# Resident second weights of the experts, read through a register on TensorE

### What is the reference?

```python
def _attn(xn):                       # 16 heads of 8 channels, 256 x 256 scores each
    q = xn @ Wq + bq
    k = (xn @ Wk + bk) @ Wl + bl
    v = (xn @ Wv + bv) @ Wl + bl
    return softmax(q k^T / sqrt(8)) v @ Wo + bo

def _moe_forward(x, gate_w, gate_b, w1, b1, w2, b2, ln_g, ln_b):
    logits = (x @ gate_w + gate_b) / TEMP
    topk_vals, topk_idx = jax.lax.top_k(logits, 2)           # 2 of 8 experts for each token
    ...
    h = jnp.einsum('bsd,edf->bsef', x, w1) + b1              # 128 -> 512
    h = jax.nn.gelu(h, approximate=False)
    expert_out = jnp.einsum('bsef,efd->bsed', h, w2) + b2    # 512 -> 128
    out = jnp.einsum('bse,bsed->bsd', gate_probs, expert_out)
    ...                                                      # layer norm of out with ln_g, ln_b

xn = _layernorm(x)
x = x + _attn(xn) + _moe_forward(xn)
```

### What does the change do?

The second weights of all eight experts are loaded once into `w2_all`. `down` reads the tile's expert number into a register of TensorE and addresses `w2_all` with it. The DRAM record `wrec` now holds first weights and both biases (322 KB), and a tile loads it in one transfer. In the half of a block with the maxima, `load_num` now follows the first tile's `after_tile`. To make room, five working tiles of the routing and the transposed tokens now lie in buffers that later stages use (`yg`, `fin`), and GpSimd's gathers for blocks 1 and 2 wait for the last of those uses.

```diff
-W2, B1, B2, REC = 0, FF, FF + FC, FF + FC + D
+B1, B2, REC = FF, FF + FC, FF + FC + D
...
-        w1_buf, rec_buf = sb("w1_buf", [P, WB, FF]), sb("rec_buf", [P, WB, REC])
+        w_buf = sb("w_buf", [P, WB, REC])
+        w2_all = sb("w2_all", [P, E, FC, D])
...
                 expert = sp.value_load(te[0:1, q:q + 1], min_val=0, max_val=E - 1)
-                sp.dma_start(w1_buf[:, q % WB, :], w1[bass.ds(expert, 1), :, :].rearrange("e d f -> d (e f)")
-                             ).then_inc(w_loaded[q % WB], 16)
-                sp.dma_start(rec_buf[:, q % WB, :], wrec[bass.ds(expert, 1), :, :].rearrange("e p r -> p (e r)")
+                sp.dma_start(w_buf[:, q % WB, :], wrec[bass.ds(expert, 1), :, :].rearrange("e p r -> p (e r)")
                              ).then_inc(w_loaded[q % WB], 16)
...
-                load_num(b - 1)
                 if b >= LAST:
+                    load_num(b - 1)
                     return
                 for i in range(1, STEPS):
                     for side in range(2):
...
                     if i <= len(qs) - 1:
                         after_tile(qs[i - 1])
+                    if i == 1:
+                        load_num(b - 1)
...
-            def store_record(e):
-                act.dma_start(wrec[e, :, W2:B1].rearrange("p (c d) -> p c d", c=FC),
-                              w2[e].rearrange("(c p) d -> p c d", p=P)).then_inc(wrec_stored, 16)
...
+            act.dma_start(wrec[:, :, 0:B1], w1).then_inc(wrec_stored, 16)
             for e in range(E):
-                store_record(e)
+                act.dma_start(w2_all[:, e, :, :], w2[e].rearrange("(c p) d -> p c d", p=P)).then_inc(w2_in, 16)
...
             def down(q, b_free):
                 pe.wait_ge(gelu_done, FC * q + FC)
+                if q == 0:
+                    pe.wait_ge(w2_in, 16 * E)
+                expert = pe.value_load(te[0:1, q:q + 1], min_val=0, max_val=E - 1)
                 pe.wait_ge(*b_free)
                 for u in range(2):
                     for c in range(FC):
                         last = nc.tensor.matmul(b_ps[:, u * P:(u + 1) * P], h[:, q % 2, c, u * P:(u + 1) * P],
-                                                rec_buf[:, q % WB, W2 + c * P:W2 + (c + 1) * P],
+                                                w2_all[:, bass.ds(expert, 1), c, :].rearrange("p e d -> p (e d)"),
                                                 start=c == 0, stop=c == FC - 1)
```

More of the change, by code:

```diff
@@ L187, in build @@
         vare, rstd, nmr = sb("vare", [P, 4, T]), sb("rstd", [P, 4, T]), sb("nmr", [P, 4, T])
-        xTf = sb("xTf", [P, 2, BLK])
         xT = sb("xT", [P, 2, BLK], F32R)
@@ L202, in build @@
         gates = sb("gates", [P, NT, 2])
-        eq, wt = sb("eq", [P, NMAX, E]), sb("wt", [P, NMAX, E])
         wm = sb("wm", [P, NMAX])
-        sel0, sel1 = sb("sel0", [P, NMAX, E]), sb("sel1", [P, NMAX, E])
-        run = [sb(f"run{i}", [P, PAD + NMAX, E]) for i in range(2)]
         above = sb("above", [P, E, KMAX])
@@ L210, in build @@
         ahead = sb("ahead", [P, E, E])
-        upto = sb("upto", [P, max(TILES), E])
         te_f = sb("te_f", [P, max(TILES)])
@@ L226, in build @@
         fin = sb("fin", [P, FINS, T, D])
+        xTf = yg[:, 1, :, :, :].rearrange("p (a t) k d -> p a (t k d)", a=2)
+        eq, wt, sel0, sel1 = (yg[:, 2, i, :, :].rearrange("p k (n e) -> p (k n) e", e=E) for i in range(T))
+        run = [fin[:, i, :, :].rearrange("p t (n e) -> p (t n) e", e=E)[:, 0:PAD + NMAX, :] for i in (1, 2)]
+        upto = fin[:, 3:5, :, :].rearrange("p c t (n e) -> p (c t n) e", e=E)
         s_ps = ps("s_ps", [P, 2, 2, BLK])
@@ L253, in build @@
         cleared = [sem(f"cleared{i}") for i in range(2)]
+        w2_in = sem("w2_in")
         sent = [sem(f"sent{g}") for g in range(NG)]
@@ L284, in build @@
         W_FIRST, W_SMALL = 16 * 9, 16 * 7
-        WREC_DMAS = 16 * (E + 2)
+        WREC_DMAS = 16 * 3
         STRIPS = 16 * 8
@@ L528, in gather @@
                     pool.wait_ge(mix_step, (c - YG) * MIX + 2)
+                if c == 1:
+                    pool.wait_ge(logits_ready, NB)
+                if c == 2:
+                    pool.wait_ge(dest_ready, NG)
                 for t in range(T):
@@ L668, in gelu @@
             def gelu(q):
-                act.wait_ge(w_loaded[q % WB], 32 * (q // WB + 1))
+                act.wait_ge(w_loaded[q % WB], 16 * (q // WB + 1))
                 if q >= 2:
@@ L675, in gelu @@
                     nc.scalar.activation(h[:, q % 2, c, :], c_ps[:, c // 2, c % 2 * TS:(c % 2 + 1) * TS], ACT.Gelu,
-                                         bias=rec_buf[:, q % WB, B1 + c:B1 + c + 1]).then_inc(gelu_done, 1)
+                                         bias=w_buf[:, q % WB, B1 + c:B1 + c + 1]).then_inc(gelu_done, 1)
             def softmax_exp(b, n):
@@ L968, in take_y @@
                 nc.vector.tensor_tensor(ysb[:, q % YB, :, :], b_ps[:, 0:TS].rearrange("p (u d) -> p u d", u=2),
-                                        rec_buf[:, q % WB, B2:REC].unsqueeze(1).broadcast_to((P, 2, D)),
+                                        w_buf[:, q % WB, B2:REC].unsqueeze(1).broadcast_to((P, 2, D)),
                                         ALU.add).then_inc(y_done, 1)
@@ L1373, in up @@
                 pe.wait_ge(xgT_ready, q + 1)
-                pe.wait_ge(w_loaded[q % WB], 32 * (q // WB + 1))
+                pe.wait_ge(w_loaded[q % WB], 16 * (q // WB + 1))
                 for c in range(FC):
@@ L1380, in up @@
                         pe.wait_ge(gelu_done, FC * (q - 1) + c + 2)
-                    last = nc.tensor.matmul(c_ps[:, c // 2, c % 2 * TS:(c % 2 + 1) * TS], w1_buf[:, q % WB, c * P:(c + 1) * P],
+                    last = nc.tensor.matmul(c_ps[:, c // 2, c % 2 * TS:(c % 2 + 1) * TS], w_buf[:, q % WB, c * P:(c + 1) * P],
                                             xgT[:, q % 2, :], start=True, stop=True)
```

### What did one profiled run look like?

The page is one execution under the profiler, slowest core; times in us unless marked ns, Lnnn a source line. Parts: engine busy times, 40 slices in busy tenths (PEclk is TensorE's granted clock), DMA queues, the critical chain, the costliest instruction groups (busy, mean ns, idle before and its releaser), DMA issues.

```text
span 1004.4 us, 19505 instructions
## 1 busy us (share of the span) xinstructions
PE 842.6 (84%) x7149; PEld 602.8 (60%) x7149; DVE 633.1 (63%) x1254; ACT 484.5 (48%) x779; POOL 362.4 (36%) x368
## 2 busy tenths in 40 slices
PE   5578898798988789899898998989899898776776
PEld 4454675657757466675756666576676757433333
DVE  7765657656576545646565563746567778676673
ACT  3315465355553536556364653737456463333332
POOL 3471200066372104745114010105427076642423
PEclk9557899989897899999899998999999999675557
DMA  7867675956647467694856748377674957243221
GB/s 278 195 199 253 192 220 177 280 186 177 177 142 212 145 164 214 182 266 146 239 185 185 197 136 238 124 205 224 184 219 137 251 198 203 63 137 64 69 54 38
DMA packets 121022, 179.66 MB, mean 179 GB/s; under 512 B 21360, under 2 KB 61936, under 8 KB 120928
## 3 DMA queue, kind: packets, MB, share of 16 engines
q1 hardware_dynamic: 91568, 127.40, 42.8%
q10 hardware_dynamic: 21168, 34.24, 12.9%
q0 software_dynamic: 8192, 16.79, 5.8%
HBM read 115.06 MB, written 65.36 MB: 180 GB/s over the span
## 4 chain that ended last, share of the span: by engine, by line
PE 59%; DVE 21%; issue 11%; DMA 4%; POOL 2%; SPq 2%; ACT 1%; ACTq 0%; POOLq 0%; DVEq 0%
PE c_ps L1381 15%; PE ab_ps L1391 14%; PE ab_ps L1348 8%; DVE mx L954 7%; PE s_ps L1335 3%; PE s_ps L1313 3%; PE ab_ps L1195 2%; DVE o_sb L976 2%; POOL xs_dram L519 2%; PE ab_ps L1358 2%; PE c_ps L1313 2%; PE ab_ps L1197 2%; PE ab_ps L1196 2%; PE ab_ps L1302 1%; DVE ysb L968 1%
## 5 line engine op out<-in xcount | busy, mean ns | idle before, releaser
L682 ACT ACTIVATE prob<-s_ps 128x1024 f32<-128x1024 f32 x256 | 253.4, 1024 | 191.7 <-PE s_ps L1335 191.7
L954 DVE TENSOR_REDUCE mx<-s_ps 128x4 f32<-128x1024 f32 x146 | 171.3, 1217 | 96.7 <-PE s_ps L1313 96.6
L675 ACT ACTIVATE h<-c_ps,rec_buf 128x256 f32<-128x256 f32 x340 | 137.1, 471 | 186.1 <-PE c_ps L1381 185.8
L1381 PE MATMUL c_ps<-xgT,w_buf 128*128 128x256 f32 x680 | 182.7, 416 | 43.9 <-issue 33.6
L1391 PE MATMUL ab_ps<-rec_buf,h 128*128 128x128 f32 x1360 | 177.0, 286 | 10.2 <-DVE mT L962 8.5
L1391 PEld LDWEIGHTS ab_ps<-rec_buf,h 128*128 128x128 f32 x1360 | 167.2, 201 | 16.0 <-issue 12.5
L1381 PEld LDWEIGHTS c_ps<-xgT,w_buf 128*128 128x128 f32 x680 | 134.4, 208 | 68.8 <-issue 38.2
L1348 PE MATMUL ab_ps<-prob,V 128*16 128x256 f32 x2048 | 156.4, 430 | 2.9
L543 POOL TENSOR_TENSOR num<-num,rden 128x512 f32<-128x512 f32 x15 | 19.1, 1275 | 372.2 <-DMA rden<-r_dram 336.1
L954 DVE TENSOR_REDUCE mx<-c_ps 128x4 f32<-128x1024 f32 x110 | 134.3, 1221 | 16.5 <-PE c_ps L1313 15.7
L519 POOL DMA_INDIRECT xs_dram<-xn,dest x128 | 123.8, 967 | 47.0 <-issue 37.3
(11 more groups left out here) (166 smaller groups left out, 858.5 us busy)
## 6 DMA issues: line engine op xcount, KB each, us to landing
rec_buf<-wrec SPq DMA_DIRECT2D x85, 322.0 KB
w_buf<-in_w SPq DMA_DIRECT2D x85, 256.0 KB
q_dram<-q_hl SPq DMA_DIRECT2D x48, 256.0 KB
k_dram<-k_hl SPq DMA_DIRECT2D x48, 256.0 KB
Qs<-q_dram ACTq DMA_DIRECT2D x60, 192.0 KB
Ks<-k_dram ACTq DMA_DIRECT2D x60, 192.0 KB
xg<-xs_dram SPq DMA_DIRECT2D x85, 128.0 KB, 5.2
y_dram<-ysb SPq DMA_DIRECT2D x85, 128.0 KB, 5.6
```

The lines of the kernel that those rows point to most:

```text
L675: nc.scalar.activation(h[:, q % 2, c, :], c_ps[:, c // 2, c % 2 * TS:(c % 2 + 1) * TS], ACT.Gelu, bias=rec_buf[:, q % WB, B1 + c:B1 + c + ...
L682: nc.scalar.activation(prob[:, n % PSLOTS], s_ps[:, n % 2], ACT.Exp, scale=SCALE).then_inc(exp_done, 1)
L954: nc.vector.tensor_reduce(mx[:, 2 * s:2 * s + 2, 4 * g + j:4 * g + j + 2].rearrange("p u j -> p j u"), banks.rearrange("p j (u k) -> p j u ...
L1381: last = nc.tensor.matmul(c_ps[:, c // 2, c % 2 * TS:(c % 2 + 1) * TS], w1_buf[:, q % WB, c * P:(c + 1) * P], xgT[:, q % 2, :], start=True ...
```

### What were the times without the change?

| | before |
|---|---|
| device time, median of 3 | 1008.11 us |
| the profiled execution: its time, its span | 1006.24 us, 1004.4 us |
| TensorE matmul (PE) busy | 842.6 us, 84% |
| VectorE (DVE) busy | 633.1 us, 63% |
| ScalarE (ACT) busy | 484.5 us, 48% |
| GpSimd (POOL) busy | 362.4 us, 36% |
| DMA moved | 179.66 MB, 179 GB/s |
| chain that ended last | PE 59%, DVE 21%, issue 11%, DMA 4% |
| `up` (L1381), `down` (L1391) in that chain | 15%, 14% |

### Did it help?

The kernel now needs 4.5% less time.

The kernel went from a median of 1010.97 us (four runs, 1005.07 to 1016.66) to 973.71 us (four runs, 962.97 to 979.68). The ratio is 0.9554, with a 95% interval of 0.9439 to 0.9668; it leaves out the executions that a slower state of the chip had disturbed (of the changed kernel's four the two longest, 978.81 and 979.68 us), and so is not the ratio of the medians, which is 0.963.

The account below looks back on a forecast made before the run. TensorE was taken to bound the kernel while the experts' tiles run, except one wait per block. 1008 - 54 (stop) + 35 (register read) + 2 (start) = 991 us; predicted 990 us, range 952 to 1035 us.

Parts of the forecast that it names:

- a stop that goes: Up product's wait once per block, 3.05 us plus 1.85 us of slower products, in eleven blocks: 54 us off the path.
- a register read on TensorE: Expert number read before each down product: 0.83 less 0.37 us hidden under transposes, for some 75 tiles: 35 us added.
- a longer start: At the kernel's start, 2 MB more of loads: 2 us added.
- one attribution: Late first weight load put down to standing behind the sums' loads; moved ahead, some 3 to 4 us earlier, wait gone.
- the case that came true: Before the down products, TensorE's sequencer reads far ahead, so the register read's cost vanishes: about 956 us.
- its worst case: Nothing of the read hidden, register-addressed products add arithmetic: together 1.0 us on each of 85 tiles, 1041 us in all.

### Why the prediction's range held, and which steps of it failed

The prediction was 990 us (952 to 1035), from 1008 us by minus 54 for a stop that goes, plus 35 for a register read on TensorE, plus 2 for a longer start. The kernel took 973.71 us. Two of the three terms and one attribution were wrong, and the errors partly cancelled, which was luck: the gain was put 11 us too high and the read 35 us too high.

**The main cause is the bytes of a tile's weight load, with the new order as the second part.** The new order issues the first tile's store and loads of each block ahead of the loads of the attention's sums. Before the change a tile loaded 578 KB, and the up products (those with an expert's first weights) stopped for a load that came late: 33.6 us in all. With 322 KB, the same order as before and the second weights resident, that wait was 14.0 us and the kernel took 0.9795 of the time; with 322 KB and the new order it was 5.4 us and 0.9554. With 578 KB in the new order, the wait stayed at 28.2 us in two transfers (0.9858 of the time) and at 29.2 us in one (1.0046). Cutting the 322 KB into two transfers left 9.8 us and 0.9712. So the number of transfers isn't the main cause. Over nine blocks of the profiled executions the small load took off 24.5 us in the old order and 29.6 to 33.0 us in the new one; the new order took off 5.7 us with the large load in two transfers and 17.8 us with the small one. In the ratio the order is worth 0.0241 with the small load (0.9795 less 0.9554) and 0.0142 with the large one, two values that the intervals of about 0.01 don't tell apart. In one block of the old order, 322 KB were in use 3.8 us after their issue, where 578 KB had taken 6.1 us. The DMA engines were full, a share of 1.02 at 300 GB/s, in the 6 us of the stop that was looked at before; there, issuing the large load earlier spread the stop over two tiles and took little of it.

**The stop.** It was named rightly, as a late weight load, and 54 us were expected: 3.05 us of idle time and 1.85 us of slower products in each of eleven blocks. Measured were 28.2 us less idle time and 15.2 us less in the up products, 43.4 us together; the span fell by 43.2 us. The term was too large because 5.4 us of waits stay, and because the slower products were sized from one block and counted in eleven (20 us), where they gave 15.2 us: only nine of the eleven waits had a slow product behind them. The two others were short and stood in one early block, so it was not one wait in each of eleven blocks either. That the products after a stop are slower shows in the records: in the 6 us after the stop of before, the granted clock was 0.72 on the mean, a mix of the 1.2 and 2.4 GHz levels, after a stretch in which TensorE had been busy for 2.62 of 6 us.

**What removes it.** The prediction put the late load down to the old order, expected it "some 3 to 4 us earlier" and the whole wait gone, and named the smaller load beside it without a price. That is the step that failed in reasoning. With the order alone the fifth tile's load did go out 3.7 us earlier in the block looked at, by more than the stop of 3.53 us, and the stop stayed: 0.95 us at that tile and 2.19 us at the next, since the loads now took 7.2 and 9.2 us to where their products began, and not 6.1. With both changes the load went out only 2.7 us earlier, and that tile did not stop.

**The register read.** 35 us were expected: 0.83 us for a read as the DMA queue on SyncE does it, less 0.37 us hidden under the two transposes, for 75 tiles. Measured was nothing: the down products (those with the second weights) are busy for 177.9 us against 177.0 us and waited 1.2 us for what the profile doesn't name. Both parts of the term were off. On TensorE's own queue a read takes 0.31 us on the median, with 0.17 us of register work behind it. And TensorE's sequencer does it not two transposes ahead but 2.1 us ahead, while the up product runs. This is a margin and not a free read: with eight reads a tile the kernel took 1374.88 us, the idle time ahead of the down products rose to 278.6 us, and in the tile looked at 3.0 us of 5.4 us of reads were hidden. The prediction had named the case that came true, a TensorE that reads far ahead and a cost that vanishes, at about 956 us, but built its sum on the other.

The Trainium skill, in "TensorE: Matmul & The Clock Gate", section "Architectural detail: the array is 16× 32×32, not 1× 128×128", gives TensorE's queue a depth of 64, where it gives those of ScalarE, VectorE and GpSimd 8. The trace agrees as far as that TensorE's sequencer is ahead by a whole up product; the depth itself no run here shows.

**The start.** 2 us were expected for 2 MB more of loads. The first store of the sums came 4.8 us later, the fourth 2.0 us, with ScalarE's queue held by the loads of the resident weights until 56.1 us and TensorE waiting 3.6 us for the copy behind them. The size was about right, as far as it shows: among the kernels tried, the fourth store varied from 292.0 to 304.0 us, not in step with the edits.

**The sum.** With the measured terms it is 1008 - 43 + 0 + 2 = 967 us, among the 963 to 980 us of the runs, where the prediction had 991. Had only the read been put right, its own sum would have been 956 us, below every run. The range of 952 to 1035 us held the time because it spanned the read from nothing to nearly its worst case, and the 54 us for the stop were an upper bound.

**What stays open.** The kernel with the order alone was 1.4% faster than before by the ratio, but its profiled execution was its longest (1004.59 us of 983.34 to 1004.59) and shows only 5.4 us less of the stop; where its other runs gained is not shown. That the order does little for the large load rests also on the kernel with one transfer of 578 KB, whose wait was 29.2 us in one of its shorter executions (1005.95 us of 1000.95 to 1022.77). Nor is it settled whether the second transfer of a small record costs anything: the intervals overlap. That a stop at an up product ends with a landing load is inferred, since the profile puts these waits down to nothing it records; the distances from the issues, and the wait's falling with the bytes, are the evidence.

### What carries over to other kernels?

Where a load comes late, look at the DMA share in the stretch of the stop before moving its issue: if the engines are full there, fewer bytes help first, and an earlier issue helps once the bytes fit. Weights that fit on chip and are chosen at run time can be addressed by a register on TensorE, if products without a new wait stand ahead of the read to cover it; price such a read by how far TensorE's queue runs ahead, and not by what a read costs on another engine's queue. Price a stop on TensorE by its idle time and the slower products behind it together: here these were 28.2 and 15.2 us.

### What did the runs show of the hardware?

- A register read on TensorE's queue was recorded with 0.31 us on the median with one read a tile, 0.30 us with eight, and eight in a row came 0.67 us apart in the tile looked at. On SyncE the same reads had a median of 0.48 us in the trace of after, up to 1.64 us. The Trainium skill, in "DMA: Bandwidth & Descriptors", section "Latency and other measured facts", gives a floor of about 600 ns for a `tensor_load`: the spacing of 0.67 us agrees with it, the record of 0.30 us by itself doesn't.
- Stops in every tile, 3.28 us on the mean (278.6 / 85), went with slower work around them: with eight reads a tile TensorE's matmuls were busy for 166 us more, at a mean granted clock of 0.797 against 0.882.
- A load of 578 KB among other traffic took 6.1 us from its issue to the product that waited for it before, at a DMA share of 1.02, and 7.2 and 9.2 us when it was issued earlier, at shares of 0.68, 0.97 and 0.91 in the stretches from 603 to 618 us. A load of 322 KB took 3.8 us in the old order and 5.3 us in the new one to products that had waited 0.44 and 0.11 us for it.
